# Block sums on GpSimd, row halves, bf16 signs and merged narrow values in an eight-layer transformer kernel

### What does this kernel compute?

```python
x = x + L0_xattn(layernorm(x), ctx)        # 16 heads of 16
x = x + L0_ffn(layernorm(x))               # 8 selectors, argmax gate
x = x + L1_xattn(layernorm(x), ctx, seg)   # 16 latent heads, window mask
x = x + L1_ffn(layernorm(x))               # small-head attention, then 8 experts
x = x + L2_xattn(layernorm(x), ctx, keep)  # one head of 256
x = x + L2_ffn(layernorm(x))               # binarised weights
x = x + L3_xattn(layernorm(x), ctx, pad)   # 32 heads of 8, 8 key groups
x = x + L3_ffn(layernorm(x))
...
# inside L1_ffn ("1f")
kv_d = x @ kv_d_w; q_d = x @ q_d_w
k_p = kv_d @ k_u_w; q_p = q_d @ q_u_w; v = kv_d @ v_u_w
k_r = x @ rope_k_w; q_r = q_d @ rope_q_w      # both turned by rope
...
# L3_xattn ("3")
k = ctx @ w_k.T; v = ctx @ w_v.T              # 8 groups of 8 columns
...
# L3_ffn ("3f")
q = where(w > thr, 1, where(w < -thr, -1, 0)); w_t = q * mean(abs(w))
h = square(relu(x @ w_fc_t.T)); out = h @ w_proj_t.T
```

### What does the change do?

Four means are now taken over the sum of their two blocks, which GpSimd adds into a free part of an old weight tile beforehand: the first weights of "1f", the query weights of "3", and the context of each stream. The mean of the ternary hidden weights is taken over a bf16 copy of the signs with a bf16 matrix of ones. The up-projections of "1f", which had one product over 128 rows padded with zeros, become products over rows 64 to 127 and over rows 0 to 63. The values of layer "3" are computed together with the latent keys and values of layer "1" ("1 kv"), into a tile of their own, and the job "3 v" goes. The hidden part of the last layer is filled, relu'd and squared as three blocks and then two. The job lists are reordered around this, the routing is split in two jobs on VectorE, and four jobs get a warming product ahead of them.

```diff
+FIRST_HIDDEN = 3
...
-W1_NAMES = [("kvc", KB * KVC), ("dq", KB * QC)]
+W1_NAMES = [("kvcv", KB * 2 * KVC), ("dq", KB * QC)]
...
-W3_NAMES = [("q", KB * WIDTH), ("k", KB * WIDTH), ("v", KB * G3 * HD3), ("o", KB * WIDTH)]
+W3_NAMES = [("q", KB * WIDTH), ("k", KB * WIDTH), ("o", KB * WIDTH)]
...
-    ('0f onehot', 1), ('ctx mean', 0), ('0f mod', 1), ('prep out', 0), ('1 zT', 1), ('1 qT', 0, 0), ('1 qc', 1),
-    ('1 r', 1), ('prep c in',), ('1 q', 1, 0), ('1 qT', 0, 1), ('1 q', 1, 1), ('ctx mean', 1), ('1 s', 0, 0),
-    ('1 qT', 1, 0), ('1 s', 0, 1), ('1 qT', 1, 1), ('prep out', 1), ('1 s', 1, 0), ('1 t', 0, 0), ('1 s', 1, 1),
-    ('1 t', 0, 1), ('1 av', 0, 0), ('1 av', 0, 1), ('1 out', 0, 0), ('1 out', 0, 1), ('1 t', 1, 0), ('1f zT', 0),
-    ('prep 2T',), ('1 t', 1, 1), ('1f kq', 0), ('1 av', 1, 0), ('1f rows', 0), ('1 av', 1, 1), ('1 out', 1, 0),
-    ('1f qk', 0), ('1 out', 1, 1), ('1f s', 0), ('1f zT', 1), ('prep c q',), ('1f kq', 1), ('1f rows', 1),
-    ('prep c fc',), ('1f qk', 1), ('1f t', 0, 0), ('1f s', 1), ('1f t', 0, 1), ('1f av', 0, 0), ('1f t', 1, 0),
-    ('1f ao', 0, 0), ('3 v', 0), ('1f t', 1, 1), ('1f o', 0), ('1f av', 1, 0), ('1f out', 0), ('1f ao', 1, 0),
-    ('1f h', 0), ('1f o', 1), ('1f router', 0), ('1f out', 1), ('1f gu', 0, 0), ('1f h', 1), ('1f gu', 0, 1),
...
+    ('0f onehot', 1), ('ctx mean', 0), ('0f mod', 1), ('prep out', 0), ('1 zT', 1), ('1 qc', 1), ('1 r', 1),
+    ('1 qT', 0, 0), ('1 q', 1, 0), ('1 qT', 0, 1), ('1 q', 1, 1), ('1 s', 0, 0), ('ctx mean', 1), ('1 qT', 1, 0),
+    ('prep c in',), ('1 s', 0, 1), ('1 qT', 1, 1), ('prep out', 1), ('1 s', 1, 0), ('1 t', 0, 0), ('1 s', 1, 1),
+    ('1 t', 0, 1), ('prep 2T',), ('1 av', 0, 0), ('1 av', 0, 1), ('1 out', 0, 0), ('1 out', 0, 1), ('1 t', 1, 0),
+    ('1f zT', 0), ('1 t', 1, 1), ('1f kq', 0), ('1 av', 1, 0), ('1f rows', 0), ('1 av', 1, 1), ('1 out', 1, 0),
+    ('1f qk', 0), ('1 out', 1, 1), ('1f s', 0), ('1f zT', 1), ('1f kq', 1), ('1f rows', 1), ('1f t', 0, 0),
+    ('1f t', 0, 1), ('1f qk', 1), ('1f av', 0, 0), ('1f s', 1), ('1f ao', 0, 0), ('prep c fc',), ('1f o', 0),
+    ('1f t', 1, 0), ('1f out', 0), ('1f t', 1, 1), ('1f h', 0), ('1f av', 1, 0), ('1f router', 0), ('1f ao', 1, 0),
+    ('1f gu', 0, 0), ('1f o', 1), ('prep c q',), ('1f out', 1), ('1f gu', 0, 1), ('1f h', 1), ('1f m', 0, 0),
+    ('1f router', 1), ('1f gu', 1, 0), ('1f gu', 1, 1), ('1f m', 0, 1), ('1f moe', 0, 0), ('1f m', 1, 0),
...
-    ('0 ask', 0), ('0 ask', 1), ('0 z', 0), ('0 ref rows', 0), ('prep sel',), ('0f ask', 0), ('0 z', 1),
-    ('0 ref rows', 1), ('1 ask', 0), ('0f ask', 1), ('masks', 1), ('1 ask', 1), ('masks', 0), ('1 p', 0, 0),
-    ('1 p', 0, 1), ('1 p', 1, 0), ('1 p', 1, 1), ('1f ask', 0), ('1f ask', 1), ('1f s', 0, 0), ('1f s', 0, 1),
...
+    ('0 ask', 0), ('0 ask', 1), ('0 z', 1), ('prep sel',), ('0 z', 0), ('0 ref rows', 0), ('0f ask', 0),
+    ('0 ref rows', 1), ('1 ask', 0), ('0f ask', 1), ('ctx mean', 0), ('prep c in',), ('1 ask', 1), ('ctx mean', 1),
+    ('masks', 0), ('masks', 1), ('1 p', 0, 0), ('1 p', 0, 1), ('1 p', 1, 0), ('1 p', 1, 1), ('1f ask', 0),
+    ('1f ask', 1), ('1f s', 0, 0), ('1f s', 0, 1), ('1f s', 1, 0), ('1f s', 1, 1), ('1f res', 0), ('prep c q',),
...
-WARM = {('0 zT', 0): 9, ('0 ref', 0): 1, ('0 k', 0): 3, ('1 zT', 0): 2, ('2 s', 1, 0): 1, ('3 s', 0, 0): 2,
-        ('3 s', 1, 0): 2, ('3f zT', 1): 1}
+WARM = {('0 zT', 0): 9, ('0 ref', 0): 1, ('0 k', 0): 3, ('0 v', 1): 1, ('1 zT', 0): 2, ('0f mod', 1): 1,
+        ('1 qc', 1): 1, ('1f kq', 1): 1, ('2 s', 1, 0): 1, ('3 s', 0, 0): 2, ('3 s', 1, 0): 2, ('3f zT', 1): 1}
...
+        w2f = W0["fc"]
...
+        values3 = [W0["q"][:, s * G3 * SLOT:(s + 1) * G3 * SLOT] for s in range(STREAMS)]
+        keys3 = [w1q[:, s * KB * HPG * P:(s + 1) * KB * HPG * P] for s in range(STREAMS)]
+        signs, ones_signs = sb("signs", KB * FF3, BF16), sb("ones_signs", P, BF16)
...
-        mask1, mask2, mask3 = (sb_each(n, P) for n in ("mask1", "mask2", "mask3"))
+        mask2, mask3 = (sb_each(n, P) for n in ("mask2", "mask3"))
+        mask1 = above
+        in_sum, q_sum = W0["k"][:, 0:WIDTH], W0["k"][:, WIDTH:2 * WIDTH]
+        ctx_sum = [W0["v"][:, s * P:(s + 1) * P] for s in range(STREAMS)]
...
+        def by_kind(ap, cols=None, at=0):
+
+            kinds = ap.rearrange("p (c m) -> p c m", c=2)
+            kinds = kinds[:, :, at:at + cols] if cols else kinds
+            return kinds.rearrange("p c (h n) -> p c h n", h=LF)
...
+            ins = G.memset(ones_signs[:, :], 1.0)
...
+                elif name == "prep c in":
+                    for t in range(STREAMS):
+                        moved(pool, "0 k", t)
+                    pool.wait_ge(in_scaled, 1)
+                    first = W1F["first"]
+                    G.tensor_tensor(in_sum, first[:, 0:WIDTH], first[:, WIDTH:2 * WIDTH], ALU.add).then_inc(in_added, 1)
+                elif name == "prep c q":
+                    for t in range(STREAMS):
+                        moved(pool, "0 k", t)
+                    pool.wait_ge(loaded["w3"], 16)
+                    G.tensor_tensor(q_sum, W3["q"][:, 0:WIDTH], W3["q"][:, WIDTH:2 * WIDTH], ALU.add).then_inc(q_added, 1)
+                elif name == "ctx mean":
+                    for t in range(STREAMS):
+                        moved(pool, "0 v", t)
+                    pool.wait_ge(cxT_loaded[s], 16)
+                    G.tensor_tensor(ctx_sum[s], cxT[s][:, 0:P], cxT[s][:, P:2 * P], ALU.add).then_inc(ctx_added[s], 1)
...
-                    copy_out((name, s), values1[s][:, 0:KVC], lambda bank: bank[:, 0:KVC])
+                    bank = filled(act, name, s)
+                    S.activation(heads(values3[s][:, :], G3)[:, :, HD0], ones[:, 0:G3], ACT.Copy)
+                    S.activation(heads(values3[s][:, :], G3)[:, :, 0:HD3], heads(bank[:, KVC:2 * KVC], G3), ACT.Copy)
+                    S.activation(values1[s][:, :], bank[:, 0:KVC], ACT.Copy).then_inc(emptied(name, s), 1)
...
-                elif name == "3 v":
...
                     bank = filled(act, name, s)
-                    out = big[s][:, 0:KB * HPG * P].rearrange("p (b h k) -> p b h k", b=KB, h=HPG)
+                    act.wait_ge(w2f_ready, 1)
+                    act.wait_ge(w3f_ready, 2)
+                    out = keys3[s][:, :].rearrange("p (b h k) -> p b h k", b=KB, h=HPG)
...
                 elif name == "3f h":
+                    cut = FIRST_HIDDEN * P
+                    act.wait_ge(first_hidden[s], 1)
+                    S.activation(big[s][:, 0:cut], bank_of((name, s))[:, 0:cut], ACT.Relu).then_inc(relu_first[s], 1)
                     bank = filled(act, name, s)
-                    S.activation(big[s][:, 0:FF3], bank[:, 0:FF3], ACT.Relu).then_inc(emptied(name, s), 1)
+                    S.activation(big[s][:, cut:FF3], bank[:, 512:512 + FF3 - cut], ACT.Relu).then_inc(emptied(name, s), 1)
...
                     i = s
                     w, tmp = W3F[("fc", "proj")[i]], weight_tmp
+                    target = (signs[:, :], w)[i]
                     vec.wait_ge(loaded["w3f"], 16)
                     filled(vec, "prep query")
                     now(V.tensor_scalar(tmp, w, ternary[:, 4 + i:5 + i], None, ALU.is_lt))
-                    V.scalar_tensor_tensor(out=w, in0=w, scalar=ternary[:, 2 + i:3 + i], in1=tmp, op0=ALU.is_gt, op1=ALU.subtract).then_inc(w3f_ready, 1)
+                    V.scalar_tensor_tensor(out=target, in0=w, scalar=ternary[:, 2 + i:3 + i], in1=tmp, op0=ALU.is_gt, op1=ALU.subtract).then_inc(w3f_ready, 1)
                     vec.wait_ge(w3f_ready, i + 1)
...
-                    centre((name,), W3F["fc"], W3F["fc"], KB, False)
+                    centre((name,), signs[:, :], W3F["fc"], KB, False)
...
                 elif name == "1f rows":
                     bank = filled(vec, name, s)
                     vec.wait_ge(act_read[s], 3)
-                    rope = heads(heads_out[s][:, 0:512], 2 * LF)[:, :, RD:2 * RD]
-                    tmp = heads(tA[s][:, :], 2 * LF)
-                    rotate(rope, heads(bank[:, 2 * P:4 * P], 2 * LF), rope_f[s][:, 0:RD], rope_f[s][:, RD:2 * RD], 2 * LF, RD, tmp, emptied(name, s))
+                    half = RD // 2
+                    rope, tmp, turning = by_kind(heads_out[s][:, 0:512])[:, :, :, RD:2 * RD], by_kind(tA[s][:, :]), by_kind(bank[:, :], P, P)
+                    cosine, sine = (rope_f[s][:, i * RD:(i + 1) * RD].unsqueeze(1).unsqueeze(1) for i in range(2))
+                    V.tensor_tensor(rope, turning, cosine.to_broadcast([P, 2, LF, RD]), ALU.mult)
+                    V.tensor_tensor(tmp[:, :, :, 0:half], turning[:, :, :, half:RD], sine[:, :, :, 0:half].to_broadcast([P, 2, LF, half]), ALU.mult)
+                    V.tensor_tensor(tmp[:, :, :, half:RD], turning[:, :, :, 0:half], sine[:, :, :, half:RD].to_broadcast([P, 2, LF, half]), ALU.mult)\
+                        .then_inc(emptied(name, s), 1)
...
                 elif name == "3f h":
+                    cut = FIRST_HIDDEN * P
```

(98 more changed lines are left out.)

10 lines of the change are left out of this document (5 added, 5 removed), and 78 rows, old and new, of tables (ACT_ORDER, DVE_ORDER, PE_ORDER, POOL_ORDER).

### What does the profiler show before the change?

How to read it: one execution, slowest core, us unless ns; L and a number is a source line. 1 busy time by engine, 2 the same in 40 slices (tenths; PEclk the granted TensorE clock), 3 DMA queues, 4 the chain that set the end, 5 groups by cost and what they waited for, 6 DMA issues and landing times.

```text
span 186.2 us, 3808 instructions; the slowest of 8 cores (181.8 to 186.2 us)
## 1 busy us (share of the span) xinstructions
PE 171.3 (92%) x1284; PEld 129.7 (70%) x1284; DVE 121.4 (65%) x544; ACT 91.2 (49%) x229; POOL 63.3 (34%) x96
## 2 busy tenths in 40 slices
PE   7399799999799999999988999999998989999894
PEld 7398779867366879594766775455876657696893
DVE  1015829888999999971396726648727697773531
ACT  3023687847454399867234652323315264774230
POOL 4011400216529217090081722200013399882200
PEclk9759999999999999999999999999999999999999
DMA  5999999969930000000000000000000000000001
GB/s 74 260 219 322 222 322 310 308 217 360 328 126 2 0 5 0 0 0 4 0 0 0 5 2 4 0 0 0 0 0 4 2 0 4 0 2 4 0 4 56
DMA packets 5891, 14.73 MB, mean 79 GB/s; under 512 B 2288, under 2 KB 4080, under 8 KB 5360
## 3 DMA queue, kind: packets, MB, share of 16 engines
q1 hardware_dynamic: 5728, 14.41, 26.5%
q10 hardware_dynamic: 144, 0.07, 0.1%
HBM read 14.22 MB, written 0.26 MB: 78 GB/s over the span
## 4 chain that ended last, share of the span: by engine, by line
PE 68%; DVE 17%; POOL 4%; DMA 4%; issue 3%; ACT 2%; SPq 0%; DVEq 0%
PE general_psum L1130 13%; PE score_psum L1145 8%; PE general_psum L1145 7%; PE general_psum L1137 6%; POOL prob_rows L530 4%; PE score_psum L1329 4%; PE general_psum L1496 4%; DMA w<-in_w 4%; PE general_psum L1561 4%; PE general_psum L1416 3%; DVE prob_rows L816 2%; PE general_psum L1389 2%; PE score_psum L1137 2%; PE score_psum L1357 2%; PE score_psum L1179 2%
## 5 line engine op out<-in xcount | busy, mean ns | idle before, releaser
L476 POOL TENSOR_TENSOR rstd<-var_eps,minus_half 128x1 f32<-128x1 f32 (+1 forms) x18 | 10.5, 587 | 72.4 <-DVE var_eps L768 72.3
L1130 PE MATMUL general_psum<-const,prob_rows 128*128 128x128 f32 x194 | 27.0, 277 | 1.5 <-POOL prob_rows L530 1.0
L530 POOL TENSOR_TENSOR prob_rows<-prob_rows,peak 128x512 f32<-128x512 f32 x24 | 24.2, 1040 | 7.3 <-DVE peak L816 7.3
L1130 PEld LDWEIGHTS general_psum<-const,prob_rows 128*128 128x128 f32 x194 | 21.5, 141 | 6.7 <-POOL prob_rows L530 4.2
L816 DVE CUSTOM_DVE_ANT_0 prob_rows<-score_psum,mask 128x128 f32<-128x128 f32 x96 | 20.9, 286 | 2.9 <-PE score_psum L1357 2.6
L655 ACT ACTIVATE probs<-general_psum 128x512 f32<-128x512 f32 x28 | 15.6, 599 | 7.4 <-PE general_psum L1130 6.9
L1145 PE MATMUL score_psum<-wm,zT 128*128 128x512 f32 x32 | 14.4, 592 | 0.0
L562 ACT ACTIVATE big<-general_psum 128x512 f32<-128x512 f32 x16 | 9.2, 594 | 9.0 <-PE general_psum L1130 8.2
L562 ACT ACTIVATE zT<-general_psum 128x256 f32<-128x256 f32 x16 | 6.1, 383 | 13.3 <-PE general_psum L1130 13.1
L538 POOL TENSOR_TENSOR prob_rows<-prob_rows,inverse 128x512 f32<-128x512 f32 x8 | 8.1, 1041 | 13.1 <-DVE inverse L939 13.1
L639 ACT ACTIVATE prob_rows<-prob_rows,peak 128x128 f32<-128x128 f32 x34 | 10.6, 391 | 2.4 <-DVE peak L816 2.4
(11 more groups left out here) (260 smaller groups left out, 373.8 us busy)
## 6 DMA issues: line engine op xcount, KB each, us to landing
wm<-in_wm SPq DMA_DIRECT2D x1, 3072.0 KB, 29.9
w1o<-in_w1o SPq DMA_DIRECT2D x1, 2560.0 KB, 15.4
w1q<-in_w1q SPq DMA_DIRECT2D x1, 1280.0 KB, 11.6
w3f<-in_w3f SPq DMA_DIRECT2D x1, 1280.0 KB, 19.5
w1f<-in_w1f SPq DMA_DIRECT2D x1, 842.0 KB, 19.2
w<-in_w SPq DMA_DIRECT2D x1, 832.0 KB, 21.2
w<-in_w SPq DMA_DIRECT2D x3, 256.0 KB, 7.2
w_query<-in_qr SPq DMA_DIRECT2D x1, 384.0 KB, 15.0
```

What stands on the lines that cost most here:

```text
L476: G.tensor_tensor(rstd[s][:, 0:n], var_eps[s][:, 0:n], minus_half[:, 0:n], ALU.pow).then_inc(power_out[s], 1)
L530: G.tensor_tensor(part, part, spread(top[:, a * 4:a * 4 + 4], P), ALU.subtract).then_inc(rows_lowered[s], 1)
L1130: ins = T.transpose(bank[:, b * P:b * P + P], source[:, b * P:b * P + P], ident)
```

### How long did it take before?

| what | value |
|---|---|
| time, median of 3 runs | 187.1 us |
| profiled execution, its own time | 188.11 us |
| its span on the slowest core (core 6) | 186.2 us |
| spans of the 8 cores | 181.8 to 186.2 us |
| TensorE (matmul) busy | 171.3 us, 92% |
| VectorE busy | 121.4 us, 65% |
| ScalarE busy | 91.2 us, 49% |
| GpSimd busy | 63.3 us, 34% |
| chain that ended last: TensorE, VectorE, GpSimd, DMA, ScalarE | 68%, 17%, 4%, 4%, 2% |

### Did it help?

The kernel now needs 0.63% less time.

With the change the kernel takes 186.58 us against 188.11 us for the kernel before beside it (medians of 20 runs each): ratio 0.9937, 95% interval 0.9912 to 0.9963. It is 0.6% faster, 1.2 us, where 3.7 us were forecast; the measured time lies at the upper end of the forecast range. The ratio leaves out a few slow executions of each, up to 206.94 us, which the medians contain, so it is not their quotient. The profiled execution took 186.96 us.

What follows compares the result with a forecast made beforehand. TensorE was taken to bound the kernel almost everywhere: 3.5 us of its work removed, 1 us from centring and output work, 0.5 charged for warming; of 4.0 us, 3.7 counted, giving 183.4 us, between 180.8 and 186.6.

Steps and rivals of the forecast that it cites:

- Means of the first weights and contexts: TensorE's means over block sums added on GpSimd: 0.43 us less for the first weights, 0.22 for each stream's context.
- Mean of the query weights: TensorE's mean over the two blocks added on GpSimd: half the records, 0.43 us less.
- Hidden weights' mean: TensorE's mean, 2.15 us by the record rate; bf16 signs leave one record per product, so 1.1 to 1.6 us go.
- Up-projections in row halves: Small-head layer on TensorE: if the halves run side by side, 0.43 us per stream goes, 0.86 together.
- Merging layer 3's narrow values with layer 1's latent products: On TensorE: merging the narrow values leaves the columns as they are, so no gain was counted.
- VectorE's centring of the query weights: VectorE's 0.60 us leaves the chain; with stream 0's output work filling the GpSimd wait, 1 us more.
- Stream 0's output work in the wait for GpSimd: TensorE's output work fills the wait for GpSimd's subtractions; with the query weights' centring off the chain, 1 us more.
- Warming products: Added TensorE products of 0.9 us, said to lie largely in waits, so charged at 0.5 us.
- The tail: Last layer: gives nothing, as both streams' hidden products run 4.63 us without a gap and stream 0's square ends earlier.
- The opposite way: Strongest way to no gain: stream 1's scores behind stream 0's weighted values delay GpSimd's 4.05 us, holding the experts: 187.5 us.
- The failed step: Of 4.0 us, 3.7 were counted where TensorE sets the end, since the hidden weights' mean was under VectorE's row.

### Why was the prediction wrong: the time was removed where TensorE waits anyway?

**The main cause.** The change took 3.9 us of busy time from TensorE (171.3 to 167.4; 3.5 were forecast, without the added warming products), and the kernel became 1.2 us faster (ratio 0.9937, 186.58 against 188.11 us) where 3.7 were forecast. The removal was real, but most of it lay in a stretch whose end is set by VectorE's row of jobs (masked minima, normalisation, rope). The largest term was the mean of the last layer's hidden weights, forecast at 1.1 to 1.6 us and measured at 1.7 us less of TensorE time (2.40 to 0.70 us). With all new operations in the old order of jobs, on cores that lose nothing to the clock, the stretch from the small-head layer's scores of stream 0 to those of stream 1, and the next one to the first expert product, took 9.68 and 12.45 us, against 9.69 and 12.44 in the kernel before: the term is worth 0.0 us there, and TensorE's wait for VectorE behind it grew from 0.43 to 2.12 us. Putting 2.00 us of dummy products into that wait left the total where it was (157.47 against 157.49 us, counted from layer 0's first scores to the last layer's first product). Only the new order makes the mean's size count: there its old size costs 1.38 us. But the new order by itself, with the means and up-projections at their old size, is 0.8 us slower than the kernel before (159.01 against 158.22 us, with the narrow values still merged), since it has put the mean where TensorE's time is needed. The new order first made that work costly, and the smaller operation then paid for it.

**Point by point.** The times are those between starts of the same TensorE jobs, on cores that lose nothing to the clock or to a late load; the whole, from layer 0's first scores to the last layer's first product, is 158.22 us before and 156.85 after.

- *Means of the first weights and contexts, 0.87 forecast.* At most 0.1 measured with the new operations in the old order (66.98 against 67.09 us up to the small-head layer), and seven cores of the kernel before differ by more, 66.86 to 67.10. At their old size in the new order they cost 0.34. Why the rest does not show stays open.
- *Mean of the query weights, 0.43 on TensorE.* Worth 0 in either order.
- *Hidden weights' mean, 1.1 to 1.6.* Worth 0 in the old order, as said. The forecast knew that it stood under VectorE's row and took off 0.3 us for it; it should have taken off all. TensorE's wait of 0.43 us right behind this job, in the timeline of the kernel before (the products that follow it start at 95.28 us, with the note `[0.43 <-DVE big L1027]`), said so: a job that is followed by such a wait gave nothing back here.
- *Up-projections in row halves, 0.86.* Measured 0.22 in all with the new operations in the old order (stream 0's; stream 1's lies in the stretch that gave nothing), and 0.23 and 0.21 for the two streams when the full size was put back into the new order. The mechanism was right: the two halves do run side by side. The size was off by half, and the traces of the new order with full-size and with half-row products show where it went. Stream 0's three products take 1.19 us from their start to the next job at full size and 0.85 in row halves, stream 1's 1.16 and 0.86: 0.30 to 0.34 of the 0.43 us came. The four records of the next product then take 0.54 and 0.45 us at full size, but 0.65 and 0.55 behind the row halves: 0.10 to 0.11 us went back. At full size their first weight load begins 0.21 us ahead of them (81.79 and 82.00 us), behind the row halves it begins with them (81.47 us). TensorE's timeline after, on core 5:

```profile
90.53 0.45 PE L1566 MATMUL score_psum<-w1f,qcT 64*128 64x256 f32 x1 [0.62 <-DVE peak L857]
90.54 0.48 PE L1567 MATMUL score_psum<-w1f,qcT 64*128 64x128 f32 x2
90.82 0.38 PE L1566 MATMUL score_psum<-w1f,qcT 64*128 64x256 f32 x1
90.86 0.59 PE L1568 MATMUL score_psum<-w1f,qcT 64*128 64x256 f32 x2
```

  The first record of the 256 columns starts with the 128 of the other half and outlasts them; its second record starts with the other half's 256. So 128 columns of each record's 256 may find a partner only in part, which could be the other 0.1 us; that is not shown. The Trainium skill, page "TensorE: Matmul & The Clock Gate", Part 3 "Packing small matmuls — row/col tiling", states that small matmuls, each with a tile position of its own, run concurrently in the same array; the starts at 90.53 and 90.54 agree.
- *Merging layer 3's narrow values with layer 1's latent products, 0.* Measured 0.40. Two jobs of four records of 64 columns went. "Leaves the columns as they are" overlooked that such a job takes 0.39 us from its start to the next (125.56 to 125.95 us on core 6 before), while the merged products cost nothing that shows. The one among the experts, where TensorE sets the pace, gave 0.40 (15.82 to 15.42 us from the first expert product to the first down product); the other, ahead of the experts, gave nothing.
- *VectorE's centring of the query weights, 0.60 off the chain.* The stretch to stream 1's scores lost 0.64 us in the new order, 0.21 of it by the row halves, so 0.43 are left. That this op did it is not shown: 0.85 us of added VectorE time in the same row moved this stretch by only 0.38 us, by way of GpSimd's last subtraction.
- *Stream 0's output work in the wait for GpSimd, 1.* Nothing. From stream 1's scores to the first down product it is 27.86 us after and 27.87 with the new operations in the old order. The first expert product does come 2.5 us earlier, but all of it is lost before the first down product: stream 1's output work and the query weights' mean now stand between the expert products, and new waits came, 1.37 us ahead of the first expert product for a bank that VectorE's minima hold, and 0.60 us among the experts for their gates. On the chain VectorE spends 1.40 us there on centring the hidden weights, ahead of the routing.
- *Warming products, 0.5 lost.* They cost nothing that the stretches show: up to the small-head layer, where three of the four stand, it is 66.97 us with them and 66.98 without.
- *The tail, 0.* Right: from the last layer's first product to VectorE's last addition it is 8.98 us after against 8.99 before, and the hidden products take 4.63 us in both.
- *The opposite way, 187.5 us by a later GpSimd.* Did not come: the first expert product starts 2.5 us earlier behind stream 1's scores, and GpSimd's piece on the chain there fell from 4.05 to 2.05 us. But GpSimd did not leave the chain: its share rose from 4% to 8%, since its 4.09 us of subtractions for stream 0 now stand on it ahead of stream 1's scores.

The failed step is the one that let 3.7 of 4.0 us count as lying where TensorE sets the end. Of the 1.37 us measured between those two points, the operations alone give 0.73 (about 0.12 up to the small-head layer, 0.22 for the up-projection, 0.40 among the experts); the order makes the other 0.64, together with them.

**What the whole time adds.** With the new operations in the old order, the whole kernel was no faster than before (188.18 us against 187.26, in four runs), in spite of the 0.73 us, and with eight dummy products besides it was 187.51 us against 187.57. The slowest core sets this time, and in the three kernels with the old order 8 of 24 cores took 67.86 to 68.43 us to the small-head layer, while none of 40 cores took more than 67.37 in the five with the new one. Six of the eight show ScalarE waiting for a load of weights, and the other two lost the clock; both are told at the end. Which part of this belongs to the four new warming products was not tried.

### What carries over to other kernels?

Before counting a removed job as a gain, look at the idle time in front of the next job on its engine and at who ended it: a wait there means that the removed time will be added to the wait. Where an order and an operation change together, time the operations in the old order, or the order with the old operations; here one alone gives 0.7 us between those two points (and nothing in the whole time), the other alone loses 0.8, and both together give 1.4. And on TensorE a saving that ended as a wait of 2.12 us cost four of eight cores 0.9 to 1.2 us by the clock.

### What did the runs show of the hardware beyond what was expected?

**A load that ScalarE waits for holds TensorE up.** One core of the kernel before (7), four with the new operations in the old order (1, 3, 4, 7) and one with the dummy products (6) lose 0.9 to 1.5 us at one place, between 24 and 28 us, with the clock at 1.00. ScalarE, before, core 7:

```profile
24.79 0.42 ACT L601 ACTIVATE w2f<-w2f_rows 128x256 f32<-128x256 f32 x1 [2.61 <-DMA w2f_rows<-in_w2f]
```

ScalarE waits 2.61 us for weights of a later layer, and TensorE behind it 1.67 us for a small copy that ScalarE does next. In the new order ScalarE does this copy and one more job before it turns to those weights, and none of 40 cores loses anything there. It is one exchange in ScalarE's list of jobs, in a part of the diff that is not printed.

**The start separates the cores.** Windows before, core 6 and then core 1 (window, its us, then busy us and instructions of TensorE, of its weight loads, of VectorE, ScalarE and GpSimd, the granted clock, DMA share, GB/s):

```profile
8.00:12.00 4.00, 3.62 (x17) 3.65 (x18) 0.76 (x3) 0.00 (x0) 0.55 (x1) 0.50 0.99 260
```

```profile
8.00:12.00 4.00, 3.90 (x36) 3.58 (x35) 2.45 (x8) 1.77 (x6) 0.55 (x1) 1.00 0.98 254
```

Core 6 had waited 2.10 us for a load of weights, and then did 17 records at the low clock where core 1 did 36. Its first scores came at 16.44 us against 11.99, and that is 4.4 us between cores of one kernel, more than three times the gain of this change. In the kernel after the spread is the same (12.10 to 16.35 us). The clock column can miss this: on core 1 of the kernel after it stays at 1.00, and yet the eight products after that load took 2.05 us, against 1.16 on core 5.

**VectorE's op that ends with GpSimd's.** The normalisation of one stream's 256 columns, float32 from SBUF to SBUF, took 1.21, 0.81 and 0.51 us in three kernels, each time beside GpSimd's two-input subtractions, and each time it ended close behind the end of one. Where none of them runs beside it, as at 79.24 us in the kernel after, it took 0.41 us. The Trainium skill, page "GPSIMD Engine Reference", section 1 "Specifications", has GpSimd share its SBUF interfaces with VectorE, with contention for VectorE's instructions in a 2-port mode; the durations fit that. That the op is slow beside GpSimd's subtractions and not elsewhere is shown; that the shared interface is the cause is the page's explanation, and no run here tests it.
